# Start of a mixture-of-experts kernel: other load order, other PSUM banks, one more plain product

**Profile.** The page is one execution under the profiler, slowest core; times in us unless marked ns, Lnnn a source line. Parts: engine busy times, 40 slices in busy tenths (PEclk is TensorE's granted clock), DMA queues, the critical chain, the costliest instruction groups (busy, mean ns, idle before and its releaser), DMA issues.

```text
span 255.3 us, 5256 instructions
## 1 busy us (share of the span) xinstructions
PE 250.9 (98%) x1211; PEld 207.1 (81%) x1211; DVE 223.5 (88%) x399; ACT 177.6 (70%) x328; POOL 151.8 (59%) x461
## 2 busy tenths in 40 slices
PE   7999999999999999999999999999999999999995
PEld 6766798989898989898888888888888878888874
DVE  4794789998989998989999999999987898989892
ACT  6853767777777777777776787777756556666652
POOL 0796791858686858580863466534200999999000
PEclk9999999999999999999999999999999999999999
DMA  6908043343333333333343123321000001111112
GB/s 185 333 1 272 19 124 125 126 123 125 124 123 123 123 123 123 123 125 127 123 123 116 31 100 123 123 81 42 1 1 4 0 0 42 44 41 42 41 44 82
DMA packets 7186, 23.95 MB, mean 94 GB/s; under 512 B 1152, under 2 KB 1920, under 8 KB 7168
## 3 DMA queue, kind: packets, MB, share of 16 engines
q1 hardware_dynamic: 7024, 23.50, 27.1%
q10 hardware_dynamic: 144, 0.26, 0.4%
HBM read 21.66 MB, written 2.10 MB: 93 GB/s over the span
## 4 chain that ended last, share of the span: by engine, by line
PE 94%; DVE 4%; ACT 1%; issue 0%; DVEq 0%; ACTq 0%
PE G L366 9%; PE G L365 9%; PE U L365 9%; PE U L366 9%; PE U L367 9%; PE G L367 9%; PE D L365 9%; PE D L366 8%; PE D L367 8%; PE D L399 3%; PE OB L510 1%; PE OB L365 1%; PE OB L367 1%; PE OB L366 1%; DVE a_lo L939 1%; PE G L415 1%
## 5 line engine op out<-in xcount | busy, mean ns | idle before, releaser
L1201 POOL CAST xg<-x_hl 128x64 fp32r x249 | 69.0, 329 | 33.0 <-issue 32.8
L642 ACT ACTIVATE g<-G 128x512 f32<-128x512 f32 (+1 forms) x94 | 55.6, 592 | 43.9 <-DVE a_lo L939 22.3
L953 DVE TENSOR_TENSOR g<-g,U 128x512 f32<-128x512 f32 (+1 forms) x94 | 63.5, 675 | 13.9 <-PE U L367 8.1
L939 DVE TENSOR_TENSOR a_lo<-g,a_hi 128x512 fp32r<-128x512 f32 (+1 forms) x97 | 68.6, 707 | 0.0
L629 ACT ACTIVATE a_hi<-g 128x512 fp32r<-128x512 f32 (+1 forms) x97 | 59.7, 616 | 0.7 <-DVE g L1097 0.7
L1251 POOL TENSOR_TENSOR w_raw<-y 128x32 f32 x128 | 39.1, 344 | 16.8 <-DVE y L967 16.8
L933 DVE TENSOR_TENSOR w_lo<-w_raw,w_hi 128x512 fp32r<-128x512 f32 x62 | 44.0, 709 | 0.3 <-ACT w_hi L623 0.3
L623 ACT ACTIVATE w_hi<-w_raw 128x512 fp32r<-128x512 f32 x69 | 43.0, 623 | 0.0
L365 PE MATMUL D<-a_hi,w_hi 128*128 128x512 f32 (+2 forms) x92 | 33.4, 363 | 0.0
L366 PE MATMUL D<-a_lo,w_hi 128*128 128x512 f32 (+2 forms) x92 | 32.5, 354 | 0.0
L367 PE MATMUL D<-a_hi,w_lo 128*128 128x512 f32 (+2 forms) x92 | 32.4, 353 | 0.0
(11 more groups left out here) (204 smaller groups left out, 499.2 us busy)
## 6 DMA issues: line engine op xcount, KB each, us to landing
w_raw<-skill_w SPq DMA_DIRECT2D x23, 768.0 KB, 4.3
acc<-xT SPq DMA_DIRECT2D x8, 256.0 KB, 5.7
out_dram<-w_raw SPq DMA_DIRECT2D x7, 256.0 KB, 2.0
y<-shared_w SPq DMA_DIRECT2D x2, 256.0 KB, 4.8
y<-shared_w ACTq DMA_DIRECT2D x1, 256.0 KB, 2.9
cond_er<-condT SPq DMA_DIRECT2D x16, 4.0 KB
out_dram<-w_raw SPq DMA_DIRECT2D x2, 128.0 KB, 1.7
const_sb<-const SPq DMA_DIRECT2D x1, 213.0 KB, 6.2
```

What stands on the lines that cost most here:

```text
L642: act.activation(g[(ring + j) % NB][:, 0:w], G[j % 2][:, 0:w], ACT.Gelu_apprx_tanh).then_inc(gelu_done, 1)
L939: dve.tensor_tensor(a_lo[a][:, 0:w], U[q % 2][:] if early else g[a][:, 0:w], a_hi[a][:, 0:w].bitcast(f32), ALU.subtract).then_inc(alo_done, 1)
L953: dve.tensor_tensor(U[j % 2][:] if early else g[a][:, 0:w], g[a][:, 0:w], U[j % 2][:, 0:w], ALU.mult).then_inc(mul_done, 1)
L1201: last = pool.tensor_copy(x[:, :, i * S:(i + 1) * S], x_hl[:, :, ds(row[i], S)])
```

**Timings so far.**

| what | value |
|---|---|
| median of 3 runs | 256.84 us (256.14 to 256.99) |
| the profiled execution's own time | 257.12 us |
| span of the profiled execution | 255.3 us |
| PE busy | 250.9 us (98%) |
| DVE busy | 223.5 us (88%) |
| ACT busy | 177.6 us (70%) |
| POOL busy | 151.8 us (59%) |
| share of PE in the chain that ended last | 94% (DVE 4%, ACT 1%) |

**Computes.**

```python
# x (128, 32, 128), router_logits (128, 8); H = 128, I = 512, E = 8, top 2, all float32
def _gemma_mlp(x, gate_w, up_w, down_w):
    g = jnp.einsum('bsh,hi->bsi', x, gate_w)
    u = jnp.einsum('bsh,hi->bsi', x, up_w)
    return jnp.einsum('bsi,ih->bsh', jax.nn.gelu(g, approximate=True) * u, down_w)
rw = jax.nn.softmax(router_logits, axis=-1)
w, sel = jax.lax.top_k(rw, 2)
w = w / w.sum(axis=-1, keepdims=True)
...
# sum over the experts of weight * _gemma_mlp(x, expert), for the two chosen ones
out = out + _gemma_mlp(x, shared_gate, shared_up, shared_down)
x = x + out
# then a second layer on x: x W_base^T + b_base + 2 * (low-rank terms of rank 16, weighted by the logits)
```

**Patch.** The first tile of x is the first transfer of SP's queue, followed by chunk 1 of the shared weights and the early constants; the logits move to the head of ACT's queue, ahead of chunk 0. The tile of ones has 128 columns instead of 512, and there are 4 warming products instead of 7. The first step's up product becomes plain, as its gate product was. The third step's gate and up products go to two banks idle at that time, OB and D0, and the matmuls with the logits' counts move between its high and its low products. ACT does the softmax's exponential first, and the split of chunk 1 before the GELU's table load; DVE finishes the top two before it makes the low parts of chunk 0 and of the first tile.

```diff
@@ -65,7 +65,7 @@
 GU = 2 * I
 WC = GU + NB * H
 NC = 3
-WARM = 7
+WARM = 4
 CH = WC // NC
 
 
@@ -301,17 +301,23 @@
 
             return r // 2 if isinstance(r, int) else r >> 1
 
+        def g_bank(q):
+
+            return OB if q == 2 else G[q % 2]
+
+        def u_bank(q):
+
+            return D[0] if q == 2 else U[q % 2]
+
         @block.sync
         def _(sp):
-            sp.dma_start(logits[:], cond).then_inc(cond_in, 16)
-
             def load_shared(k):
                 c = slice(k * CH, (k + 1) * CH)
                 sp.dma_start(sh_raw[:, c], shared_w[:, c]).then_inc(shared_in[k], 16)
 
             sp.dma_start(acc[:, 0:N], xT[:, 0:N]).then_inc(x0_in, 16)
+            load_shared(1)
             sp.dma_start(const_sb[:, 0:C_EARLY], const[:, 0:C_EARLY]).then_inc(const_in, 16)
-            load_shared(1)
             load_shared(2)
             for t in range(1, TILES):
                 sp.dma_start(acc[:, t * N:(t + 1) * N], xT[:, t * N:(t + 1) * N]).then_inc(x_in[t - 1], 16)
@@ -401,44 +407,51 @@
                 if j == NB - 1:
                     last.then_inc(down_done, 1)
 
-            def plain_unit(v, after_step=()):
+            def first_unit():
+
+                raw, x = acc[:, 0:N], (x_hl[:, 0, 0:N], x_hl[:, 1, 0:N])
+                gate, up = ([slice((2 * j + k) * P, (2 * j + k + 1) * P) for j in range(NB)] for k in range(2))
+                pe.wait_ge(shared_in[0], 16)
+                pe.wait_ge(x0_in, 16)
+                pe.matmul(G[0][:], sh_raw[:, gate[0]], raw, start=True, stop=True).then_inc(gate_done, 1)
+                pe.matmul(U[0][:], sh_raw[:, up[0]], raw, start=True, stop=True).then_inc(up_done, 1)
+
+                pe.wait_ge(sh_hi_done, 1)
+                pe.wait_ge(x_hi_done, 1)
+                pe.matmul(G[1][:], sh_hi[:, gate[1]], x[0], start=True, stop=False)
+                pe.wait_ge(sh_lo_done[0], 1)
+                pe.matmul(G[1][:], sh_lo[:, gate[1]], x[0], start=False, stop=False)
+                pe.wait_ge(x0_lo_done, 1)
+                pe.matmul(G[1][:], sh_hi[:, gate[1]], x[1], start=False, stop=True).then_inc(gate_done, 1)
+                product(U[1][:], (sh_hi[:, up[1]], sh_lo[:, up[1]]), x, True, True).then_inc(up_done, 1)
+
+                pe.wait_ge(sh_hi_done, 2)
+                for bank, c in ((g_bank(2), gate[2]), (u_bank(2), up[2])):
+                    pe.matmul(bank[:], sh_hi[:, c], x[0], start=True, stop=False)
+                    pe.matmul(bank[:], sh_hi[:, c], x[1], start=False, stop=False)
+                count_products()
+                pe.wait_ge(sh_lo_done[1], 1)
+                pe.matmul(g_bank(2)[:], sh_lo[:, gate[2]], x[0], start=False, stop=True).then_inc(gate_done, 1)
+                pe.matmul(u_bank(2)[:], sh_lo[:, up[2]], x[0], start=False, stop=True).then_inc(up_done, 1)
+                plain_down(0)
+
+                pe.wait_ge(gelu_done, 2)
+                product(G[1][:], (sh_hi[:, gate[3]], sh_lo[:, gate[3]]), x, True, True).then_inc(gate_done, 1)
+                pe.wait_ge(mul_done, 2)
+                product(U[1][:], (sh_hi[:, up[3]], sh_lo[:, up[3]]), x, True, True).then_inc(up_done, 1)
+                plain_down(1)
+
+            def plain_unit(v):
 
                 x = (x_hl[:, 0, v * N:(v + 1) * N], x_hl[:, 1, v * N:(v + 1) * N])
                 for j in range(NB):
                     q = NB * v + j
                     gate, up = (slice((2 * j + k) * P, (2 * j + k + 1) * P) for k in range(2))
-                    if q >= 2:
-                        pe.wait_ge(gelu_done, q - 1)
-                    if q == 0:
-                        pe.wait_ge(shared_in[0], 16)
-                        pe.wait_ge(x0_in, 16)
-                        pe.matmul(G[0][:], sh_raw[:, gate], acc[:, 0:N], start=True, stop=True).then_inc(gate_done, 1)
-                        pe.wait_ge(sh_hi_done, 1)
-                        pe.wait_ge(x_hi_done, 1)
-                        pe.matmul(U[0][:], sh_hi[:, up], x[0], start=True, stop=False)
-                        pe.wait_ge(sh_lo_done[0], 1)
-                        pe.matmul(U[0][:], sh_lo[:, up], x[0], start=False, stop=False)
-                        pe.wait_ge(x0_lo_done, 1)
-                        pe.matmul(U[0][:], sh_hi[:, up], x[1], start=False, stop=True).then_inc(up_done, 1)
-                    elif q == 2:
-                        pe.wait_ge(sh_hi_done, 2)
-                        pe.wait_ge(mul_done, q - 1)
-                        for bank, c in ((G[0], gate), (U[0], up)):
-                            pe.matmul(bank[:], sh_hi[:, c], x[0], start=True, stop=False)
-                            pe.matmul(bank[:], sh_hi[:, c], x[1], start=False, stop=False)
-                        pe.wait_ge(sh_lo_done[1], 1)
-                        pe.matmul(G[0][:], sh_lo[:, gate], x[0], start=False, stop=True).then_inc(gate_done, 1)
-                        pe.matmul(U[0][:], sh_lo[:, up], x[0], start=False, stop=True).then_inc(up_done, 1)
-                    else:
-                        product(G[j % 2][:], (sh_hi[:, gate], sh_lo[:, gate]), x, True, True).then_inc(gate_done, 1)
-                        if q >= 2:
-                            pe.wait_ge(mul_done, q - 1)
-                        product(U[j % 2][:], (sh_hi[:, up], sh_lo[:, up]), x, True, True).then_inc(up_done, 1)
-                    if q >= 2:
-                        plain_down(q - 2)
-                    for k, f in after_step:
-                        if k == j:
-                            f()
+                    pe.wait_ge(gelu_done, q - 1)
+                    product(G[j % 2][:], (sh_hi[:, gate], sh_lo[:, gate]), x, True, True).then_inc(gate_done, 1)
+                    pe.wait_ge(mul_done, q - 1)
+                    product(U[j % 2][:], (sh_hi[:, up], sh_lo[:, up]), x, True, True).then_inc(up_done, 1)
+                    plain_down(q - 2)
 
             def unit(v, par, this, before, ring, t=None, buf=None, after_step=()):
 
@@ -538,7 +551,7 @@
                                      start=True, stop=True)
                 last.then_inc(tables_done, 1)
 
-            plain_unit(0, [(1, count_products)])
+            first_unit()
             pe.wait_ge(x_hi_done, 2)
             pe.wait_ge(x_lo_done, 1)
             plain_unit(1)
@@ -589,6 +602,7 @@
         @block.scalar
         def _(act):
 
+            act.dma_start(logits[:], cond).then_inc(cond_in, 16)
             act.dma_start(sh_raw[:, 0:CH], shared_w[:, 0:CH]).then_inc(shared_in[0], 16)
             act.wait_ge(warm_ready, 1)
             act.activation(unused[:, 0:1], g[3][:, 0:1], ACT.Exp)
@@ -606,11 +620,12 @@
                 c = slice(k * CH, (k + 1) * CH)
                 act.activation(sh_hi[:, c], sh_raw[:, c], ACT.Copy).then_inc(sh_hi_done, 1)
 
-            split_shared(0)
             act.wait_ge(negmax_ready, 1)
             act.activation(expd[:], logits[:], ACT.Exp, bias=negmax[:, 1:2], scale=1.0,
                            accum_out=expsum[:, 0:1]).then_inc(exp_done, 1)
+            split_shared(0)
             split_x(0)
+            split_shared(1)
             act.activation(unused[:, 1:2], g[3][:, 0:1], ACT.Gelu_apprx_tanh)
 
             def split_weights(v, par, k):
@@ -692,14 +707,13 @@
             def early_gelu(q):
 
                 act.wait_ge(gate_done, q + 1)
-                act.activation(g[q % NB][:], G[q % 2][:], ACT.Gelu_apprx_tanh).then_inc(gelu_done, 1)
+                act.activation(g[q % NB][:], g_bank(q)[:], ACT.Gelu_apprx_tanh).then_inc(gelu_done, 1)
 
             early_gelu(0)
-            split_shared(1)
             early_gelu(1)
             split_x(1)
+            early_gelu(2)
             split_x(2)
-            early_gelu(2)
             split_shared(2)
             split_x(3)
             early_gelu(3)
@@ -793,7 +807,7 @@
                 dve.wait_ge(dve_step, n)
 
 
-            dve.memset(g[3][:], 1.0).then_inc(warm_ready, 1)
+            dve.memset(g[3][:, 0:P], 1.0).then_inc(warm_ready, 1)
             dve.wait_ge(cond_in, 16)
             seen(step(dve.reduce_max(negmax[:, 0:1], logits[:], AX.X)))
             dve.tensor_scalar(negmax[:, 1:2], negmax[:, 0:1], -1.0, None, ALU.mult).then_inc(negmax_ready, 1)
@@ -812,13 +826,13 @@
                 dve.tensor_tensor(x_hl[:, 1, c], acc[:, c], x_hl[:, 0, c].bitcast(f32), ALU.subtract
                                   ).then_inc(done, 1)
 
-            split_shared(0)
             dve.wait_ge(exp_done, 1)
             seen(step(dve.reciprocal(expsum[:, 1:2], expsum[:, 0:1])))
             seen(step(dve.tensor_scalar(probs[:], expd[:], expsum[:, 1:2], None, ALU.mult)))
-            split_x(0, x0_lo_done)
             seen(step(dve.max(top[:], probs[:])))
             found = step(dve.max_index(top_i[:], top[:], probs[:]))
+            split_shared(0)
+            split_x(0, x0_lo_done)
             summed = step(dve.tensor_tensor(topsum[:, 0:1], top[:, 0:1], top[:, 1:2], ALU.add))
             seen(found)
```

(2 more changed lines are left out.)

**Effect.** Run time went up by 1.0%.

| | before | after |
|---|---|---|
| median | 256.65 us (256.14 to 257.47, 6 runs) | 259.12 us (258.65 to 260.32, 6 runs) |
| ratio to before | 1 | 1.0103, 95% interval 1.0074 to 1.0133 |
| the profiled execution's own time | 257.12 us | 259.99 us |
| its span | 255.3 us | 258.2 us |
| first down product starts | 10.64 us | 13.62 us |

The last two rows say where to look. The first down product stands behind the same three steps in both kernels. Up to it the changed kernel lost 2.98 us; behind it, it lost nothing. The profiled execution of the changed kernel is 0.87 us above its median, so the trace shows a somewhat larger loss than the median does. Two executions, one of 644.57 us in the last experiment and one of 1422.6 us of the kernel before beside it, are left out of every median and ratio.

What follows compares the result with a forecast made beforehand. PE was taken to bound the kernel. An earlier start (0.7 us) less the plain up product (0.17 us) and half speed (0.35 us) wins about 0.2 us, giving 256.6 us, range 255.7 to 257.9 us.

Steps and rivals of the forecast that it cites:

- Both there at 4.1 us: Start of the kernel: x, now first, and chunk 0, now second, both landed at 4.1 us, at about 300 GB/s.
- 0.7 us won at the start: First gate product: its start moves from 4.83 to about 4.1 us, a gain of 0.7 us.
- If full speed still comes at 6.7 us: First products on PE: the earlier start only adds 0.7 us of half-speed time, so 0.35 us is lost.
- the way to the other side: PE's pause after warming may delay full speed; second step's six matmuls at half speed lose 1.4 us, about 258.0 us; slower 0.26.
- 0.17 us for the plain up product: First step's up product: three 0.23 us matmuls become a plain one of 0.86 us, so 0.17 us is lost.
- Free banks and reordered ACT and DVE work win nothing: Borrowed banks and new ACT and DVE order: they remove waits that PE did not have, so no gain.

Runs made afterwards that it cites:

- the last experiment: The changed kernel with 7 warming products instead of 4, all else as changed; ratio 1.0079 to the kernel before the change, median 258.91 us over six runs.

**Why the prediction was wrong.**

The main cause of the measured 1.0%: PE now stands still between its warming products and its first real one, and its first real products run at half speed after that. Chunk 0 of the shared weights landed at 5.93 us, the four warming products ended at 3.15 us, and after the 2.8 us of pause PE ran at half speed until about 11.1 us, against 6.7 us before. With ten warming products, which left no pause, the changed kernel took 257.42 us instead of 259.12 us, 1.0021 of the time before instead of 1.0103; the two plain first products took 1.08 and 0.86 us there instead of 2.07 and 1.71 us, though they started only 0.26 us earlier. The late chunk by itself is the smaller part: the 0.46 us that were left then hold it and the 0.17 us of the plain up product. With the transfers as before the change and seven warming products, the rest of the change took 1.0007 of the time before.

Point by point:

- **"Both there at 4.1 us": wrong for chunk 0, and the first step that failed.** The prediction took x and chunk 0 to land together at 4.1 us, from the throughput of that stretch. For x that was nearly right, about 4.25 us (issued at 0.75 us, 3.5 us to landing). Chunk 0 landed at 5.93 us. It had been first in its queue, 2.9 us from issue to landing; now it is issued 0.44 us later behind the logits and takes 4.74 us. Put ahead of the logits it landed at 4.88 us, against 5.45 to 5.93 us in three traces behind them, and still took 4.13 us. Up to 3.5 us ACT's queue had moved 0.00 MB in the changed kernel, 0.12 MB with the chunk ahead of the logits, and all 0.26 MB in the kernel before. A sum of bytes over throughput says when all of them are there, not whose come first: x and chunk 1 on the other queue moved beside it. The Trainium skill's page "DMA: Bandwidth & Descriptors", section "Two DMAs through the same engine are not ordered", says that within one queue of one engine descriptors start in order; the earlier landing with the swap agrees with it, but shows that this is the smaller part, at most 1.05 of the 2.3 us by which the chunk landed later than in the kernel before. What the rest owes to chunk 1 and what to x, both beside it on the other queue, was not run.
- **0.7 us won at the start: the sign was wrong.** The start went from 4.83 to 5.97 us, 1.14 us lost.
- **"If full speed still comes at 6.7 us": the second step that failed, and the one that carries most of the measured loss.** The prediction had it as the likely case and charged half speed with 0.35 us; the trace shows about 1.6 us. (Against its forecast the start missed by more, 1.84 us, but with the pause filled the kernel won 1.7 us back although the start stayed late.) With the pause that the change makes, full speed came at about 11.1 us in the trace of the changed kernel, about 9.2 us with the old transfers and four warming products. The prediction did name the pause as the way to the other side, and gave a slower kernel a chance of 0.26; that mechanism was right. Its half speed and plain product come to 1.92 us there (0.17 + 0.35 + 1.4), and all but the start came to 1.84 us in the trace, though it fell on the first step's up product and the second step's three gate matmuls, not on all six matmuls of the second step. Its 258.0 us were too low because they were counted from a start at 4.1 us. Even that start would not have saved the time: with the old transfers and four warming products the first product started at 4.41 us, ahead of the kernel before, and the kernel took 258.30 us, 1.3 us more than before.
- **0.17 us for the plain up product: right, but too small to be seen in the time.** It takes 0.86 us at full speed in the run with ten warming products. With the old transfers and seven warming products, which leaves only this, the smaller tile of ones, the banks and the order on ACT and DVE of the change, the ratio was 1.0007 (0.9997 to 1.0016).
- **Free banks and reordered ACT and DVE work win nothing: right.** The same kernel shows it, to within 0.4 us. In the kernel before PE waited for neither.

What stays open: why one run with the old transfers and seven warming products, with a pause of only 0.5 us, had half speed until about 9.2 us (it took 258.51 us, the slowest of eleven); its other runs were not traced, so whether they had a pause is not known. Nor was the changed kernel's own spread, 258.65 to 260.32 us, traced beyond the run of 259.99 us.

**What to carry to other kernels.**

Warming products have to last until the first operands have landed, not for a fixed count: a pause behind them can cost the first real work its full speed, and more of them need not cost much: with ten the last ended about when the chunk landed, and the kernel was within 0.5 us of the time before. Before a small transfer is put ahead of a large one that PE waits for, look at which operand lands last, and count the queue that it stands in, not the bytes of all. Where the column of the clock shows 1.00, compare the durations of equal matmuls at the start and in the middle.

**What the runs showed of the hardware.**

- The granted clock is given as 1.00 over stretches in which a 512-column matmul took 0.43 us, and over those in which it took 0.23 us. Only the durations show the half speed at the start.
- The same 256 KB of chunk 0 took 2.9 us from issue to landing as the first of its queue beside logits, x and constants on the other, and 4.13 us, also as the first of its queue, where x and chunk 1 stood first on the other. Behind the logits it took 4.3 to 4.7 us in three traces. The 4 KB of logits took 2.6 us at the head of SP's queue and 3.7 us at the head of ACT's, with x at the head of SP's. The issues of the first 16 us, the first two lines in the kernel before, the others in the changed kernel, where the logits are ahead of the chunk (tiles, queue, operation, count, KB each, us to landing):

```profile
y<-shared_w ACTq DMA_DIRECT2D x1, 256.0 KB, 2.9
...
logits<-cond SPq DMA_DIRECT2D x1, 4.0 KB, 2.6
...
y<-shared_w ACTq DMA_DIRECT2D x1, 256.0 KB, 4.7
...
logits<-cond ACTq DMA_DIRECT2D x1, 4.0 KB, 3.7
```
